# A graph layer and a mixture of experts on one core: gathering rows of x and transforming them in place of a stored table of transformed rows

**Profiler page.** How to read it: one execution, slowest core, us unless ns; L and a number is a source line. 1 busy time by engine, 2 the same in 40 slices (tenths; PEclk the granted TensorE clock), 3 DMA queues, 4 the chain that set the end, 5 groups by cost and what they waited for, 6 DMA issues and landing times.

```text
span 697.9 us, 13012 instructions
## 1 busy us (share of the span) xinstructions
PE 488.9 (70%) x2936; PEld 410.7 (59%) x2936; DVE 432.9 (62%) x1356; ACT 292.4 (42%) x651; POOL 300.4 (43%) x328
## 2 busy tenths in 40 slices
PE   6988700027505877697778988798999999999500
PEld 4766500016404767576667876697899987777400
DVE  4576417717522867488677886855566677777742
ACT  1677704205502564454655546543344434333100
POOL 1000047477067106727747470520000277766673
PEclk9999955558856999799999999999999999999855
DMA  4589696432323343634635443333222478877783
GB/s 139 198 291 313 196 363 231 136 111 81 125 78 116 107 131 122 209 97 143 226 125 175 153 151 114 121 105 129 70 77 77 142 219 256 247 236 232 213 252 99
DMA packets 84887, 115.25 MB, mean 165 GB/s; under 512 B 14516, under 2 KB 72780, under 8 KB 84560
## 3 DMA queue, kind: packets, MB, share of 16 engines
q1 hardware_dynamic: 56368, 67.51, 30.3%
q0 software_dynamic: 13328, 33.15, 15.6%
q10 hardware_dynamic: 15120, 13.77, 5.9%
HBM read 65.52 MB, written 48.95 MB: 164 GB/s over the span
## 4 chain that ended last, share of the span: by engine, by line
PE 38%; DVE 17%; issue 15%; ACT 8%; DMA 7%; POOL 6%; DVEq 3%; SPq 2%; ACTq 2%; POOLq 0%
PE bank L1062 6%; PE bank L1146 5%; PE bank L1150 4%; PE bank L1128 4%; PE bank L1147 4%; PE bank L1124 4%; PE bank L1125 4%; PE bank L1135 4%; DVE hb L961 3%; POOL dispatched_rows L479 3%; PE bank L1029 3%; DVEq L960 3%; ACT hThi L606 3%; DVE xr L988 2%; ACT bank L562 2%
## 5 line engine op out<-in xcount | busy, mean ns | idle before, releaser
L479 POOL DMA_INDIRECT dispatched_rows<-gx,posi x98 | 100.9, 1029 | 140.8 <-DVE posi L917 89.0
L494 POOL DMA_INDIRECT gx<-expert_rows,posi x98 | 98.7, 1007 | 130.0 <-DMA expert_rows<-yb 99.0
L1146 PE MATMUL bank<-w2hi,hThi 128*128 x420 | 120.9, 318 | 31.7 <-ACT hThi L606 28.6
L600 ACT ACTIVATE hb<-hb 128x512 f32<-128x512 f32 x105 | 66.3, 631 | 128.2 <-DVE hb L961 118.1
L980 DVE TENSOR_TENSOR hTlo<-bank,hThi 128x512 fp32r<-128x512 f32 x105 | 72.3, 688 | 71.8 <-ACT hThi L606 71.7
L1147 PE MATMUL bank<-w2lo,hThi 128*128 x420 | 112.2, 292 | 0.0
L1146 PEld LDWEIGHTS bank<-w2hi,hThi 128*128 128x128 f32 x420 | 82.3, 196 | 44.0 <-issue 42.7
L961 DVE TENSOR_TENSOR hb<-bank,b1bc 128x512 f32<-128x512 f32 x105 | 72.3, 688 | 47.5 <-PE bank L1128 28.9
L1124 PE MATMUL bank<-w1hi,xThi 128*128 x210 | 97.3, 463 | 1.1 <-ACT xThi L596 1.1
L596 ACT ACTIVATE xThi<-bank 128x256 fp32r<-128x256 f32 x105 | 40.2, 383 | 134.3 <-PE bank L1029 134.3
L1125 PE MATMUL bank<-w1lo,xThi 128*128 x210 | 86.8, 413 | 0.0
(11 more groups left out here) (167 smaller groups left out, 773.7 us busy)
## 6 DMA issues: line engine op xcount, KB each, us to landing
xin<-dispatched_rows SPq DMA_DIRECT2D x105, 128.0 KB
expert_rows<-yb ACTq DMA_DIRECT2D x105, 128.0 KB
w_stage<-w SPq DMA_DIRECT2D x16, 512.0 KB, 7.2
transformed_rows<-xt SPq DMA_DIRECT2D x7, 1036.0 KB, 5.6
xa<-x SPq DMA_DIRECT2D x7, 896.0 KB, 6.3
xr<-gnn_rows SPq DMA_DIRECT2D x49, 128.0 KB, 3.6
out<-xr SPq DMA_DIRECT2D x49, 128.0 KB, 3.2
xr<-x SPq DMA_DIRECT2D x6, 896.0 KB, 7.3
```

The source lines that it names most:

```text
L479: pool.indirect_dma_start(xs, bass.IndirectOffsetOnAxis(posi[:, k, i:i + 1], 0), gx[:, SLOT[k], 0:D], None, bounds_check=XS_ROWS - 1, oob_ ...
L494: pool.indirect_dma_start(gx[:, c + i * GT, 0:D].bitcast(I32), None, ys, bass.IndirectOffsetOnAxis(posi[:, k, i:i + 1], 0), bounds_check=X ...
L1146: pe.matmul(o, lhs, weights(w2hi, at, c * D, D), start=c == 0, stop=False)
```

**Old kernel.**

| what | value |
|---|---|
| median of 3 runs | 699.06 us (697.58 to 701.76) |
| profiled execution, its own time | 699.63 us |
| span of the profile | 697.9 us |
| TensorE busy | 488.9 us (70%) |
| VectorE busy | 432.9 us (62%) |
| ScalarE busy | 292.4 us (42%) |
| GpSimd busy | 300.4 us (43%) |
| moved by DMA | 115.25 MB, mean 165 GB/s |

**Reference program.**

```python
# graph attention layer; edge_index = [src, dst], only the first n edges reach the output
x = x + gnn(layernorm(x), ...)
xt = (x @ weight).reshape(-1, 4, 64)
alpha = softmax(leaky_relu(xt[row] . attn_l + xt[col] . attn_r, 0.01), axis=1)   # over the 4 heads
tmp = einsum('nh,nhd->nd', alpha[:n], xt[col[:n]])          # one gathered row per node
out = broadcast of tmp to all 4 heads
# mixture of 8 experts, top 2
x = x + ffn(layernorm(x), ...)
cw = the two largest of softmax(xf @ gate_w + gate_b), at their experts, else 0
y_e = gelu(xf @ W1[e] + b1[e]) @ W2[e] + b2[e]              # 256 -> 512 -> 256
out = sum over e of cw[:, e] * y_e
```

**Patch.** No table is stored. For each node tile the kernel gathers two rows of x itself (for the destination and for the source) and loads the node's own row; they are transposed and multiplied on TensorE, and the scales are applied to the scores and attention weights of a group. 14 tiles are taken before the expert loop, the other 35 inside it. The weights of the experts are loaded where their low parts will stand. Biases of the experts are added in PSUM by a matmul with a one-hot column against bias rows split in two halves of 32 rows, instead of on VectorE; the second product leaves PSUM through ScalarE. Group sizes go from (4, 3, 7, 7, 7, 7, 7, 7) to (4, 3, 7, 7, 7, 7, 7, 4, 3), and a group's rows stand in slots counted round over 14. While the loop also transforms rows, each of its three PSUM products has one bank, later two.

```diff
-FAST = (((2, 2, 2), (2, 2, 2), (0, 0, 0), (2, 2, 2), (2, 0, 0), (2, 0, 0)),
-        ((1, 0), (0, 0), (4, 3), (0, 0), (4, 3), (0, 0)), 4, 1)
...
+SIZES = (4, 3, 7, 7, 7, 7, 7, 4, 3)
+PLAN = {2: (-1, THIRD), 3: (6, SEVEN), 4: (15, SEVEN), 5: (24, SEVEN), 6: (33, SEVEN), 7: (42, FOUR), 8: (50, THREE)}
+AHEAD = {3: -7, 4: -7, 5: -7, 6: -7, 7: -5, 8: -7}
...
+            def gathers(k0, k1):
+                for k in range(k0, k1):
+                    if before(k) >= 0:
+                        pool.wait_ge(f_turn, before(k) + 1)
+                        pool.wait_ge(f_stat, before(k) + 1)
+                    at, t = k // GT, k % GT
+                    for i in range(2):
+                        pool.indirect_dma_start(gathered(k)[:, i, :], None, x,
+                                                bass.IndirectOffsetOnAxis(edge[:, at, i * GT + t:i * GT + t + 1], 0)
+                                                ).then_inc(f_rows[home(k)], 16)
...
+            def turn_rows(k):
+
+                pe.wait_ge(f_rows[home(k)], 32 * uses(k))
+                if k >= front_back(k):
+                    pe.wait_ge(f_turned, k - front_back(k) + 1)
+                transpose_pair(front_banks(k)[0], gathered(k)[:, 0, :])
+                transpose_pair(front_banks(k)[0][:, D:2 * D], gathered(k)[:, 1, :]).then_inc(f_turn, 1)
...
+            def row_product(k):
+                pe.wait_ge(f_turned, k + 1)
+                if k >= front_back(k):
+                    pe.wait_ge(f_out, k - front_back(k) + 1)
+                for i, (a, b) in enumerate(((0, TW), (TW, GW))):
+                    for c in range(KC):
+                        at = i * D + c * P
+                        ins = pe.matmul(front_banks(k)[2][:, a:b], turned[:, k % 2, at:at + P], wcat[:, c, a:b],
+                                        start=c == 0, stop=c == KC - 1)
+                ins.then_inc(f_prod, 1)
...
+                pe.matmul(o, oh[:, j:j + 1].to_broadcast([ROWS, P]), br[:, 0:HID], start=False, stop=False)
...
+                pe.matmul(o, oh[:, j:j + 1].to_broadcast([ROWS, P]), br[:, HID:HID + D], start=False, stop=False)
...
             for j in range(-1, TILES + 2):
+                k, kp = AT.get(j), AT.get(j - 1)
...
                 if j + 1 < TILES:
                     turn_x(j + 1)
                     places[j + 1] = place(j + 1)
                 if j >= 2:
                     second_product(j - 2, places.pop(j - 2))
+                if kp is not None:
+                    own_row_product(kp)
+                if k is not None:
+                    turn_rows(k)
...
                 if 1 <= j <= TILES:
                     turn_h(j - 1)
                 if j + 1 < TILES:
                     first_product(j + 1, places[j + 1])
...
+                if k is not None:
+                    row_product(k)
+                    turn_own(k)
```

More of the change, by code:

```diff
@@ L24 @@
 RING = 4
+EARLY = 6
+PRO = 14
 XR = 3
@@ L79, in gnn_moe @@
     START = [sum(SIZES[:g]) for g in range(GROUPS + 1)]
-    BASE = [START[g] if g < BEFORE else GT * (g % 2 == 0) for g in range(GROUPS)]
     GROUP = [g for g in range(GROUPS) for _ in range(SIZES[g])]
-    SLOT = [BASE[g] + k - START[g] for k, g in enumerate(GROUP)]
-    assert START[GROUPS] == NT and START[BEFORE] <= GT and max(SIZES) <= GT
+    SLOTS = 2 * GT
+    SLOT = [k % SLOTS for k in range(NT)]
+    BASE = [START[g] % SLOTS for g in range(GROUPS)]
+    OWN = [START[g] % GT for g in range(GROUPS)]
+    assert START[GROUPS] == NT and all(OWN[g] + SIZES[g] <= GT for g in range(GROUPS))
+    assert START[BEFORE] == GT and START[BEFORE + 1] == PRO == SLOTS
     TILES, DUMMIES = pieces(n, E)
@@ L108, in complete, with home, before, uses @@
         return min(TILES, 2 * START[max(FROM, GROUP[k]) + 1] + E - 1)
+    FRONT = {k: PLAN[GROUP[k]][0] + AHEAD[GROUP[k]] + k - START[GROUP[k]] for k in range(PRO, NT)}
+    AT = {j: k for k, j in FRONT.items()}
+    assert len(AT) == NT - PRO and min(AT) == -1
+    def home(k):
+        return k if k < RING + EARLY else (k - RING - EARLY) % RING
+    def before(k):
+        return -1 if k < RING + EARLY else home(k) if k < 2 * RING + EARLY else k - RING
+    def uses(k):
+        return 1 if before(k) < 0 else 1 + uses(before(k))
     xs = nc.dram_tensor("dispatched_rows", [XS_ROWS, D], F32).ap()
@@ L138, in gnn_moe @@
         edge = sb("edge", [P, SEVENS, 2 * GT], I32)
[L139 to L143, removed]
+        own = sb("own", [P, NT, E + 1])
+        st = sb("st", [P, SLOTS, 2, 6])
+        ln = [sb(f"ln_{i}", [P, 2 * GT]) for i in range(9)]
+        rst = sb("rst", [P, GT, 2])
+        sc2 = sb("sc2", [P, GT, 2, H])
         sc = sb("sc", [P, GT, H])
@@ L183, in gnn_moe @@
         ti = sb("ti", [P, 3, LEVELS], I32)
+        eqt = sb("eqt", [P, ROWS])
+        oh = sb("oh", [ROWS, P], F32R)
+        br = sb("bias_rows", [ROWS, HID + D], F32R)
+        wcat = sb("wcat", [P, KC, AW + 1])
+        gx = sb("gx", [P, SLOTS, GW])
+        xr = sb("xr", [P, GT, D])
+        rows = sb("rows", [P, RING, 2, D])
+        xo = sb("xo", [P, RING, D])
+        turned = sb("turned", [P, 2, 2 * D])
+        turned_own = sb("turned_own", [P, 2, D])
+        squares = sb("squares", [P, D])
         with ExitStack() as early:
@@ L187, in first @@
                 return early.enter_context(nc.sbuf_tensor(name, shape, dt))
[L189 to L194, removed]
+            rows0 = first("rows0", [P, EARLY, 2, D])
+            gwr = first("gwr", [P, KC, D])
+            wt = first("w_turned", [P, 2, D])
             attnp = first("attnp", [P, 2, KC])
-            early.enter_context(nc.sbuf_tensor("gap1", [P, 2 * D - 18 - 2 * GT * H], F32))
-            wcat = first("wcat", [P, KC, AW])
             gatew = first("gatew", [P, KC, E])
@@ L211, in gnn_moe @@
         xTlo = sb("xTlo", [P, KC * P], F32R)
+        yb = sb("yb", [P, YR, D])
         xin = sb("xin", [P, XR, D])
[L213 to L217, removed]
+        s_w = [sem(f"s_w{e}") for e in range(E)]
+        s_whi, s_wlo, s_brows, s_bhi, s_blo = (sem(k) for k in ("s_whi", "s_wlo", "s_brows", "s_bhi", "s_blo"))
         s_const, s_wcat, s_attn, s_gw, s_gb, s_edge, s_gwr = (
@@ L222, in gnn_moe @@
                              "s_centred"))
[L223 to L227, removed]
+        f_rows = [sem(f"f_rows{i}") for i in range(RING + EARLY)]
+        f_own = [sem(f"f_own{i}") for i in range(RING)]
+        f_turn, f_turned, f_prod, f_out, f_stat = (
+            sem(k) for k in ("f_turn", "f_turned", "f_prod", "f_out", "f_stat"))
+        f_own_turn, f_own_turned, f_own_prod, f_own_out = (
+            sem(k) for k in ("f_own_turn", "f_own_turned", "f_own_prod", "f_own_out"))
+        s_steps = sem("s_steps")
         s_xin, s_x2st = ([sem(f"{k}{i}") for i in range(2)] for k in ("s_xin", "s_x2st"))
@@ L246, in use, with gathered, front_banks, front_back @@
         def use(k):
-            return SLOT[:k + 1].count(SLOT[k])
+            return k // SLOTS + 1
+        def gathered(k):
+            return rows[:, home(k), :, :] if home(k) < RING else rows0[:, home(k) - RING, :, :]
+        def front_banks(k):
+            return (bank[0], bank[1], bank[3]) if k < PRO and k % 2 == 0 else (bank[5], bank[6], bank[7])
+        def front_back(k):
+            return 2 if k < PRO else 1
+        rank_bank = bank[2][:, 0:GT * E]
+        count_bank = bank[2][:, GT * E:GT * E + E]
+        oh_bank = bank[2][0:ROWS, P:2 * P]
+        own_product = slice(D, D + E + 1)
+        assert GT * E + E <= P
+        ALONE = max(AT) + 3
+        def h_bank(j):
+            return bank[5] if j >= ALONE and j % 2 else bank[1]
+        def hT_bank(j):
+            return bank[7] if j >= ALONE and j % 2 else bank[3]
+        def y_bank(j):
+            return bank[6] if j >= ALONE and j % 2 else bank[4]
+        def bank_back(j):
+            return 2 if j > ALONE else 1
         def seven_rows(dram, g):
@@ L265, in cuts, with sevens_before @@
             return [(m * i // parts, m * (i + 1) // parts) for i in range(parts)]
+        def sevens_before(g):
+            return sum(START[i] // GT < START[g] // GT for i in range(GROUPS))
         XN = [len(list(pieces_of(g))) for g in range(GROUPS)]
@@ L272, in gnn_moe, with planned @@
         END = max(TILES + 3, int(COMB[-1]) + 2)
+        def planned(j, engine):
+            parts = (0, 0)
+            for at, plan in PLAN.values():
+                if at <= j < at + len(plan[engine]):
+                    parts = tuple(a + b for a, b in zip(parts, plan[engine][j - at]))
+            return parts
         @block.sync
         def _(sp):
+            sp.dma_start(edge[:, :, :], edges).then_inc(s_edge, 16)
+            sp.dma_start(gatew[:, :, :], gate_w.rearrange("(c p) m -> p c m", p=P)).then_inc(s_gw, 16)
+            sp.dma_start(gwr[:, :, :], gw.rearrange("(c p) m -> p c m", p=P)).then_inc(s_gwr, 16)
             for i, a in enumerate((attn_r, attn_l)):
@@ L298, in _, with load_own @@
[L298 to L307, removed]
```

(269 more changed lines are left out.)

345 lines of the change are left out of this document (134 added, 211 removed).

**Effect.** Run time went up by 11.8%.

The changed kernel takes 782.31 us, the median of 4 runs (779.31 to 786.88); the kernel before, timed beside it, takes 700.18 us. The ratio is 1.1183 (95% interval 1.1116 to 1.1249): 12% slower, where 3% faster was forecast. The profiled execution has a span of 777.5 us.

What follows compares the result with a forecast made beforehand. TensorE was taken to bound the loop: first expert tile at 80 us, 530 us of TensorE work and 25 us of bubbles end it at 635 us; a 43 us tail gives 678 us, range 645 to 712 us.

Steps and rivals of the forecast that it cites:

- At 0.15 us per instruction that is 0.32 us, 34 us over 105 tiles: Expert loop on TensorE: the two added bias matmuls per tile cost 0.32 us, 34 us over 105 tiles.
- A tile of the loop takes 3.8 us: Saturated loop, 430 to 550 us: 759 matrix instructions at 24 per tile are 31.6 tiles, 3.8 us each.
- the 4.1 us of the sum: Expert loop: TensorE time per tile with the bias matmuls, entered as 105 x 4.1 + 98, or 530 us.
- The first expert tile at 80 us, 71 us sooner: Opening: gathers start near 6 us, so the first expert tile comes at 80 us, 71 us sooner.
- the forecast's own bad case: In-loop front costs 3.6 us a tile, opening 95 us as weights and gathers share DMA engines: 721 us; no separate chance.
- A transform in the loop costs 2.8 us: Expert loop: transposes and products for each of 35 node tiles take about 2.8 us on TensorE, 98 us in all.
- 25 us of bubbles from single banks: Expert loop: single buffering of the banks until the last front tile adds 25 us of bubbles.
- The starved stretch will be filled: Stretch after the first expert tile, TensorE busy 78.46 of 126 us: it also gets work to fill it.
- the tail stays: After the last product: gathers and combination unchanged in pace, about 43 us.
- the 555 us of the forecast: Expert loop, first tile at 80 us to end at 635 us: 530 us of TensorE work plus 25 us of bubbles.

**Why the prediction was wrong.**

The main cause of the slowdown (700.18 to 782.31 us) is that the bias products, the two matmuls per expert tile that now add the biases in PSUM, use 64 rows of TensorE's array between products that use 128. With their operands padded by zero rows to 128, and nothing else altered, the changed kernel took 718.75 us: 63.6 of the 82.1 us lost. A pair of products of the same sizes, put alone into the kernel before, made it 765.39 us with 64 rows and 713.62 us with 128. With 64 rows the weights of the bias product, and of the product behind it, are not loaded ahead: in the timeline their loads begin 0.01 us ahead of their own matmuls, where others begin 0.12 us ahead and overlap the matmul before. A tile without a wait takes 4.60 us with 64 rows, 3.80 with 128 and 3.48 with the bias products deleted.

The Trainium skill's page "TensorEngine Tiling (Array Packing)", under Key Properties, says that changing the tiling mode drains TensorE. This trace is in line with it, though it does not show the drain itself: each bias product and its neighbours take 0.40 us more with 64 rows than with 128 (0.21 + 0.31 + 0.58 against 0.11 + 0.12 + 0.47), twice in a tile. No run put two products of 64 rows side by side, so whether the price is that of the change of rows or of the product itself stays open.

Point by point:

- *"At 0.15 us per instruction that is 0.32 us, 34 us over 105 tiles"*, for the two bias products: this is the step that failed most. A mean over all instructions of a saturated stretch was taken as the price of a new one, without looking at its shape (and two at 0.15 us are 0.30, which hardly matters here). The mechanism (two more products per tile on the engine that sets the pace) was right; the term measured 1.13 us a tile (3.47 to 4.60), 119 us over 105 tiles, 85 more than forecast. Only the version with 128 rows costs what was forecast, 0.33 us.
- *A tile of the loop takes 3.8 us*: that was a stretch divided by its tiles, waits included. A tile without a wait takes 3.47 us, so this error hid part of the first: with the true bias term it gives 4.60, against the 4.1 us of the sum, 53 us too little over 105 tiles.
- *The first expert tile at 80 us, 71 us sooner*: this is the second step that failed. It came at 126.88, 24.3 us sooner than 151.17. The direction was right, and the size a third; the forecast's own bad case had 95 us. Part of the miss was tested: ScalarE issued 16 weight loads ahead of its first copy, which then began at 31.93 us. With the loads issued by SyncE, and later, the first tile came at 111.41 us and the kernel took 764.7 us. The other 31 us were not tested; the trace shows the work of the first two groups on VectorE and ScalarE there, with TensorE waiting for ScalarE to empty a bank (line, what it waited for, us in total, times, longest):

```profile
PE bank L1150 <- ACT own L616: 25.1, 8, 11.8
```

- *A transform in the loop costs 2.8 us*: it measured 2.43 us, 85 us for 35 tiles, 13 us less than forecast.
- *25 us of bubbles from single banks*: the loop lost 44 us beside its work (611.9 - 105 x 4.60 - 85), but not from single banks. From 200 to 400 us, while they were in use, TensorE was busy 199.8 of 200 us. It was idle for 26.5 us of the loop, mostly ahead of 200 us, and the granted clock from 126.88 to 200 us was 0.75, which leaves some 17 us for slower matrix work. The longest wait is 11.4 us for gathered rows, whose issue stood on GpSimd behind 14 scatters (this is read from the trace alone):

```profile
180.75 1.11 PE L1150 MATMUL bank<-ident,rows 128*128 128x128 f32 x4 [11.41 <-DMA rows<-x,edge]
```

- *The starved stretch will be filled* and *the tail stays*: both held. TensorE was busy 119.25 us from 174 to 300 us instead of 78.46, and the tail behind the last expert product was 38.7 us instead of 39.5. The forecast counted 43 us, from a product that was not the last.

Put together, from the forecast of 678 us: +47 for the opening, +53 for the tiles, -13 for the transforms, +19 for idle time and slow clock, -4 for the tail, which is 780, against a span of 777.5; the difference is rounding in the forecast's sum. The idle time is what is left of the measured loop, so this has to come out and proves nothing.

The bias products are not the whole miss. With 128 rows, where they cost what was forecast, the kernel still took 718.75 us, slower than before. Its loop lasted 548.3 us, near the 555 us of the forecast, so what was left of the miss is the opening, 47 us late. That the loop came so near is in part luck: a tile took 3.80 us and not 4.1, while TensorE was idle for 40.3 us, more than the 25 us allowed.

The rest of the change did not gain either. With the bias products deleted, and the biases then added nowhere, the kernel still took 707.52 us, 1.1% more than before: against 85 us of transforms stand an opening some 23 us shorter and waits of the early loop that took up most of the rest. So the transforms roughly cancel the wait that the change removes, and the bias products make the loss.

**What to carry to other kernels.**

When work moves to the engine that already sets the pace, price the new instruction by its own shape and place, and not by the mean of its neighbours. In this kernel a short product that used another number of rows than the products around it cost several times what its columns suggest: with its effect on its neighbours, 0.52 us in place of 0.12. Where rows differ like this, try padding the operand with zero rows to the height of its neighbours, and read from start to start in the timeline what it costs. An engine that issues large loads may be held by them, as ScalarE was here until 30.61 us; try giving a run of large loads to an engine with nothing else to do.

**What the hardware showed that was not expected.**

A product of 64 rows and 256 columns, with the product on either side of it, took 0.40 us longer than one of 128 rows, and so did one of 512 columns. The kind of operand made no difference: 782.31 us for the kernel with a column broadcast over the array, and 778.51 us, in one run, with a plain block. All of this counts as busy time: in the changed kernel TensorE reads 50.00 of 50 us from 300 to 350 us. What gives it away is the count of instructions from 430 to 550 us, 676 against 759. And a ScalarE instruction that issues a 512 KB load took up to 6.82 us when the earlier loads were still on their way (a load took about 12 us from issue to landing), where the first took 0.47 us.
